# Query and key parts copied straight into the stacks, fronts of batches 1 and 2 between the first peaks

### What is the reference?

```python
def reference(x, ctx, g, Wq, bq, Wk, bk, Wv, bv, Wo, bo, wg, W, b):
    Q = layernorm(x) @ Wq.T + bq          # (8, 256, 128), as 16 heads of 8
    K, V = ctx @ Wk.T + bk, ctx @ Wv.T + bv
    attn = softmax(Q K.T / sqrt(8)) V     # by head
    x = x + tanh(g[0]) * (attn @ Wo.T + bo)
    t = layernorm(x)                      # 2048 tokens
    probs = softmax(t @ wg)
    e = argmax(probs)                     # one expert a token
    # the first 256 tokens of each expert, in order, are kept
    y = gate * (t @ W[e].T + b[e])        # 0 for tokens not kept
    return x + tanh(g[1]) * y
```

### Which lines change?

- The stack's lines are in another order: line 8 d + s of a head's 64 holds product s of dimension d, and the host orders the weights to suit. A part (128 lines x 256) then goes to one product's 16 lines by one SBUF to SBUF transfer of 64 KB, 12 a batch, in place of 6 stores to HBM and 4 loads (8 for batch 0).
- The two product places that no part fills hold a frame, zeros on the query's side and the constant of the maximum's lines on the key's; two transfers a stack put it there in place of a memset of the stack's key half on GpSimd. Peaks contract over 62 lines in place of 48, scores over 64 in place of 50.
- In batch 0 the first three query transfers are issued by ScalarE, the rest by SyncE.
- Projection, copy and split of batches 1 and 2, and batch 2's turn, move from before the first peaks (or beside them) to slots -8 to -3. The norms of batch 1 and 2 stay ahead of the slots.
- Statistics and norm of the later batches come two slots and one slot sooner; the one wait of `turn_quarter` on `kept` goes, and batch 0's `locate` and `kept` come a slot later. The input of batch 3 is loaded four slots sooner.
- Memsets move: one of the three value frames and `kept` from VectorE to GpSimd in slots -2 and -1.

```diff
-HROWS = PARTS * HD
-SROWS = HROWS + 2
 GROUP = P // 2
+HROWS = GROUP - 2
+SROWS = GROUP
...
 AT = dict(
-    statistics1=-28, norm1=-28, turn_xn=-26, xnT=-26, project_qk=-25, qk=-25,
-    part0=-24, rest=-24, part1=-23, part2=-22, store0=-23, store1=-22, store2=-21, load_stack=-19,
+    statistics1=-30, norm1=-29, turn_xn=-26, xnT=-26, project_qk=-25, qk=-25,
+    part0=-24, rest=-24, part1=-23, part2=-22, place0=-23, place1=-22, place2=-21,
...
-NEARER = {1: 8, 3: 3}
-PLACED = {("store0", 1): -9, ("store1", 1): -8, ("store2", 1): -7, ("load_stack", 1): -6,
-          ("part0", 1): -9, ("rest", 1): -9, ("part1", 1): -8, ("part2", 1): -8,
-          ("part0", 2): -6, ("rest", 2): -5, ("part1", 2): -4, ("part2", 2): -3,
-          ("store0", 2): -3, ("store1", 2): -2, ("store2", 2): -1, ("load_stack", 2): 1}
-LATE = {3: -5, 4: -1, 5: 7, 6: 15, 7: 23}
+PLACED = {("project_qk", 1): -8, ("qk", 1): -8, ("part0", 1): -8, ("rest", 1): -8, ("part1", 1): -7, ("part2", 1): -7,
+          ("place0", 1): -7, ("place1", 1): -6, ("place2", 1): -5,
+          ("turn_xn", 2): -7, ("xnT", 2): -7, ("project_qk", 2): -6, ("qk", 2): -6,
+          ("part0", 2): -5, ("rest", 2): -5, ("part1", 2): -4, ("part2", 2): -4,
+          ("place0", 2): -4, ("place1", 2): -3, ("place2", 2): -2,
+          ("norm1", 3): -4, ("locate", 0): 17, ("kept", 0): 17}
+LATE = {3: -9, 4: -1, 5: 7, 6: 15, 7: 23}
...
+        q_places = ((0, 1, 2), (3, 4), (5,))
+        k_places = ((1, 3, 5), (2, 4), (0,))
+        def put(eng, batch, part, t, product):
+            eng.dma_start(stack[batch % STACKS][product::HD, t],
+                          parts[batch % 2][:, part, t, :]).then_inc(stack_in[batch % STACKS], DMA)
...
+            def frame_stack(i):
+                for product in (PARTS, PARTS + 1):
+                    sp.dma_start(stack[i][product::HD], frame[:]).then_inc(framed[i], DMA)
+            def put_part(batch, part):
+                wait(sp, (part0_ready, part1_ready, part2_ready)[part], batch)
                 wait(sp, st_mm, batch - STACKS, UNITS, UNITS)
+                for product in q_places[part]:
+                    put(sp, batch, part, 0, product)
+                for product in k_places[part]:
+                    put(sp, batch, part, 1, product)
...
+            sp.wait_ge(frame_set, 2)
+            frame_stack(0)
             for part in range(3):
-                store_first(part, 1)
-            for part in range(3):
-                store_first(part, 0)
-            load_first(1)
-            load_first(0)
+                put_first_keys(part)
+            for part in (1, 2):
+                put_first_queries(part)
+            frame_stack(1)
...
             first_q()
+            wait(act, part0_ready, 0)
+            for product in q_places[0]:
+                put(act, 0, 0, 0, product)
             copy_xn(1)
-            copy_qk(1)
-            copy_xn(2)
-            copy_qk(2)
...
-                wait(pe, kept_ready, batch - 3 if q < 3 else batch - 2)
...
             turn_xn(1)
-            keep_busy(2)
-            project_qk(1)
-            keep_busy(2)
-            turn_xn(2)
-            keep_busy(2)
-            project_qk(2)
-            keep_busy(2)
+            keep_busy(4)
...
-        return rows.reshape(PAIRS, 2, HD, -1).transpose(2, 1, 0, 3).reshape(D, -1)
+        return rows.reshape(PAIRS, 2, HD, -1).transpose(1, 2, 0, 3).reshape(D, -1)
```

More of the change, by code:

```diff
@@ L60 @@
 TWO_ONES = 1.0019378662109375
-FRONT = ("statistics1", "norm1", "turn_xn", "xnT", "project_qk", "qk", "part0", "rest", "part1", "part2",
-         "store0", "store1", "store2", "load_stack")
-NEARER = {1: 8, 3: 3}
-PLACED = {("store0", 1): -9, ("store1", 1): -8, ("store2", 1): -7, ("load_stack", 1): -6,
[3 rows of a table removed]
-LATE = {3: -5, 4: -1, 5: 7, 6: 15, 7: 23}
+PLACED = {("project_qk", 1): -8, ("qk", 1): -8, ("part0", 1): -8, ("rest", 1): -8, ("part1", 1): -7, ("part2", 1): -7,
[5 more added lines that the diff above has]
+LATE = {3: -9, 4: -1, 5: 7, 6: 15, 7: 23}
 LATE_BIAS, LATE_WEIGHTS = 4, (10, 18)
@@ L78, in place @@
         return PLACED[work, batch]
-    return SLOTS * batch + AT[work] + (NEARER.get(batch, 0) if work in FRONT else 0)
+    return SLOTS * batch + AT[work]
 def due(slot, work):
@@ L104, in sem @@
             return es.enter_context(nc.semaphore(name))
-        qk_scr = [nc.dram_tensor(f"qk_scr{b}", (2, PARTS, HD, 2, PAIRS, SEQ), BF16, kind="Internal").ap()
-                  for b in range(NB)]
         mask_scr = [nc.dram_tensor(f"mask_scr{b}", (EXPERTS, SEQ), BF16, kind="Internal").ap() for b in range(NB)]
@@ L125, in build @@
         idle = sb("idle", [P, 512], BF16)
+        frame = sb("frame", [2 * HD, 2, PAIRS, SEQ], BF16)
         tg = sb("tg", [P, 2])
@@ L199, in build @@
         late_in = {b: sem(f"late_in{b}") for b in LATE}
-        idle_set, k0_mm, k0_ready, k0_split, k0_out = (
-            sem("idle_set"), sem("k0_mm"), sem("k0_ready"), sem("k0_split"), sem("k0_out"))
+        idle_set, k0_mm, k0_ready, k0_split = sem("idle_set"), sem("k0_mm"), sem("k0_ready"), sem("k0_split")
         wqk_in, wvo_in, we_in, pars_in, be_loaded = (
             sem("wqk_in"), sem("wvo_in"), sem("we_in"), sem("pars_in"), sem("be_loaded"))
-        parts_out = [sem("parts_out0"), sem("parts_out1")]
-        stack_in = [[sem(f"stack_in{i}_{half}") for half in range(2)] for i in range(STACKS)]
+        stack_in = [sem(f"stack_in{i}") for i in range(STACKS)]
+        frame_set, framed = sem("frame_set"), [sem(f"framed{i}") for i in range(STACKS)]
         max_in = [[sem(f"max_in{half}_{r}") for r in range(2)] for half in range(2)]
@@ L212, in build @@
         drawn, ident_ready, half_ready, const_ready = sem("drawn"), sem("ident_ready"), sem("half_ready"), sem("const_ready")
-        stack_ones, v_zero, v_ones, kept_zero = sem("stack_ones"), sem("v_zero"), sem("v_ones"), sem("kept_zero")
+        v_zero, v_ones, kept_zero = (
+            [sem(f"v_zero{i}") for i in range(3)], [sem(f"v_ones{i}") for i in range(3)], sem("kept_zero"))
         tg_ready, bias_mm, bias_ready, gbo_ready = sem("tg_ready"), sem("bias_mm"), sem("bias_ready"), sem("gbo_ready")
@@ L256, in wait @@
                 eng.wait_ge(s, count * unit)
-        def parts_landed(batch):
-            return (6 * (batch // 2 + 1) - (3 if batch % 2 == 0 else 0)) * DMA
         def stack_landed(batch):
-            return (2 * (batch // STACKS + 1) + (2 if batch % STACKS == 0 else 0)) * DMA
+            return 2 * PARTS * (batch // STACKS + 1) * DMA
+        q_places = ((0, 1, 2), (3, 4), (5,))
[3 more added lines that the diff above has]
+                          parts[batch % 2][:, part, t, :]).then_inc(stack_in[batch % STACKS], DMA)
         block = es.enter_context(nc.Block())
@@ L272, in _ @@
             sp.dma_start(x_sb[:, TILES:3 * TILES], x[:, TILES:3 * TILES]).then_inc(x_in[1], DMA)
[L274 to L302, removed]
@@ L304, in load_stack @@
-            def load_stack(batch):
-                sp.wait_ge(parts_out[batch % 2], parts_landed(batch))
-                wait(sp, st_mm, batch - STACKS, UNITS, UNITS)
[L307 to L314, removed]
+            def frame_stack(i):
+                for product in (PARTS, PARTS + 1):
+                    sp.dma_start(stack[i][product::HD], frame[:]).then_inc(framed[i], DMA)
@@ new lines, in put_part, with put_first_keys @@
+            def put_part(batch, part):
+                wait(sp, (part0_ready, part1_ready, part2_ready)[part], batch)
+                wait(sp, st_mm, batch - STACKS, UNITS, UNITS)
+                for product in q_places[part]:
+                    put(sp, batch, part, 0, product)
+                for product in k_places[part]:
+                    put(sp, batch, part, 1, product)
+            def put_first_keys(part):
+                sp.wait_ge(k0_split, (1, 3, 4)[part])
+                for product in k_places[part]:
+                    put(sp, 0, part, 1, product)
@@ L316, in load_quarter, with put_first_queries @@
+            def put_first_queries(part):
+                sp.wait_ge((part0_ready, part1_ready, part2_ready)[part], 1)
+                for product in q_places[part]:
+                    put(sp, 0, part, 0, product)
             def load_quarter(batch, q):
@@ L363, in _ @@
                 for part in range(3):
-                    b = due(slot, f"store{part}")
+                    b = due(slot, f"place{part}")
                     if b is not None and b > 0:
[L366 to L369, removed]
+                        put_part(b, part)
+                if slot in (-3, -1):
+                    frame_stack(2 if slot == -3 else 3)
                 b = due(slot, "store_mask")
@@ L403, in draw_first, with fill_frame, frame_last_values, zero_kept @@
                 nc.gpsimd.memset(minus_half[:], -0.5).then_inc(half_ready, 1)
-            def fill_ones(i):
-                nc.gpsimd.memset(stack[i][:, 1].bitcast(F32), TWO_ONES).then_inc(stack_ones, 1)
```

(59 more changed lines are left out.)

### What did one profiled run look like?

The page is one execution under the profiler, slowest core; times in us unless marked ns, Lnnn a source line. Parts: engine busy times, 40 slices in busy tenths (PEclk is TensorE's granted clock), DMA queues, the critical chain, the costliest instruction groups (busy, mean ns, idle before and its releaser), DMA issues. The chain is left out here.

```text
span 188.3 us, 4743 instructions
## 1 busy us (share of the span) xinstructions
PE 163.1 (87%) x1583; PEld 95.3 (51%) x1584; DVE 139.5 (74%) x372; ACT 103.7 (55%) x242; POOL 108.1 (57%) x212
## 2 busy tenths in 40 slices
PE   7977688878986978799989999999999999969960
PEld 2533113434543534366657666676665666736550
DVE  2889996696998489839886986997898762159593
ACT  2332045686965566756676666676776666521230
POOL 3499804075746484658669857429426642964740
PEclk9999555999998799969999999999999999999997
DMA  5566696205395617751554364213003001300002
GB/s 163 173 189 215 135 252 174 74 7 163 82 221 167 179 49 218 211 136 54 173 148 80 100 201 106 81 33 113 5 31 112 5 1 39 105 28 3 0 14 71
DMA packets 22295, 20.31 MB, mean 108 GB/s; under 512 B 2032, under 2 KB 17920, under 8 KB 22272
## 3 DMA queue, kind: packets, MB, share of 16 engines
q1 hardware_dynamic: 21368, 19.20, 37.1%
q10 hardware_dynamic: 904, 0.81, 1.4%
HBM read 12.51 MB, written 7.36 MB: 106 GB/s over the span
## 5 line engine op out<-in xcount | busy, mean ns | idle before, releaser
L860 DVE TENSOR_REDUCE negmax<-peak_ps 128x2 f32<-128x512 f32 x128 | 81.9, 683 | 20.2 <-PE peak_ps L1183 19.4
L679 ACT ACTIVATE probs<-st_ps 128x512 f32<-128x512 f32 x128 | 70.9, 593 | 31.7 <-PE st_ps L1193 31.5
L1183 PE MATMUL peak_ps<-stack 48*128 48x256 bf16 x256 | 45.6, 289 | 8.1 <-DVE negmax L860 7.0
L1193 PE MATMUL st_ps<-stack 50*128 50x256 bf16 x256 | 43.7, 283 | 0.0
L1234 PE MATMUL o_ps<-probs,vaug 128*32 128x256 f32 x512 | 36.4, 404 | 0.0
L1183 PEld LDWEIGHTS peak_ps<-stack 48*128 48x128 bf16 x256 | 18.0, 96 | 32.3 <-DVE negmax L860 18.2
L531 POOL TENSOR_TENSOR masked<-x2T,mask 128x512 f32<-128x512 f32 x24 | 27.5, 1161 | 0.2 <-DMA mask<-mask_scr 0.2
L1326 PE MATMUL y_ps<-weT,masked 128*128 128x128 f32 x176 | 24.0, 280 | 0.0
L1326 PEld LDWEIGHTS y_ps<-weT,masked 128*128 128x128 f32 x176 | 21.4, 192 | 1.7 <-issue 0.9
L1234 PEld LDWEIGHTS o_ps<-probs,vaug 128*32 128x32 f32 x512 | 13.7, 112 | 11.2 <-issue 4.5
L1193 PEld LDWEIGHTS st_ps<-stack 50*128 50x128 bf16 x256 | 18.1, 96 | 1.9 <-ACT probs L679 0.8
(11 more groups left out here) (168 smaller groups left out, 258.5 us busy)
## 6 DMA issues: line engine op xcount, KB each, us to landing
stack<-qk_scr SPq DMA_DIRECT2D x28, 192.0 KB, 4.0
qk_scr<-parts SPq DMA_DIRECT2D x16, 192.0 KB, 2.4
mask<-mask_scr SPq DMA_DIRECT2D x6, 512.0 KB, 3.8
qk_scr<-parts SPq DMA_DIRECT2D x16, 128.0 KB, 2.2
qk_scr<-parts SPq DMA_DIRECT2D x16, 64.0 KB, 1.6
x_sb<-in_x SPq DMA_DIRECT2D x6, 128.0 KB, 3.0
stack<-qk_scr SPq DMA_DIRECT2D x8, 96.0 KB, 2.4
out<-res SPq DMA_DIRECT2D x6, 128.0 KB, 2.0
```

Source lines behind the costliest of these rows:

```text
L679: nc.scalar.activation(probs[:, s], st_ps[s % 2][:], ACT.Exp, scale=SCALE).then_inc(exp_ready, 1)
L860: nc.vector.tensor_reduce(negmax[:, half, :, r, p], peak_ps[s % 2][:].rearrange("z (t k) -> z t k", t=TILES), axis=AX.X, op=ALU.max, negat ...
L1183: made = nc.tensor.matmul(peak_ps[s % 2][:, t * SEQ:(t + 1) * SEQ], stack[batch % STACKS][rows, 0, pair, t * P:(t + 1) * P], stack[batch % ...
L1193: made = nc.tensor.matmul(st_ps[s % 2][:, t * SEQ:(t + 1) * SEQ], stack[batch % STACKS][rows, 1, pair, t * P:(t + 1) * P], stack[batch % S ...
```

### How long did it take before?

| what | value |
|---|---|
| median of 3 runs | 191.44 us (190.47 to 191.54) |
| profiled execution: its own time, its span | 190.01 us, 188.3 us |
| busy over the span: TensorE, VectorE, ScalarE, GpSimd | 87%, 74%, 55%, 57% |
| DMA queue that SyncE issues to | 19.20 MB, 37.1% of 16 engines |
| a part stored to one place, 64 KB: issue to landing | 1.6 us |
| first peak matmul starts at | 15.62 us |

### What happened to the run time?

The kernel now needs 7.2% more time.

The changed kernel took 204.54 us (median of 4 runs, 203.83 to 205.8) beside 190.95 us for the kernel before on the same chip: a ratio of 1.0723, 95% interval 1.0644 to 1.0802. It is slower by 13.6 us, where 187.6 us was predicted. The profiled span grew from 188.3 to 202.1 us.

What follows compares the result with a forecast made beforehand. At the start only latency was taken to bound the kernel, with TensorE full from 100 us on. 191.4 - 2.9 + 1.2 - 1.5 = 188.2, and a small gain from shorter low-clock stretches made 187.6 us, between 184.0 and 190.8.

Steps and rivals of the forecast that it cites:

- Eleven transfers at that same pace: Before the first peak: SyncE issues eleven transfers at 0.45 us each by about 11.2 us; first peak some 2.9 us sooner.
- The halved DMA traffic is off the path: DMA traffic over the whole kernel: its halving was taken to lie off the path, so no time was counted for it.
- An earlier start shifts the whole chain: Pipeline of slots after the first peaks: an earlier start, 2.9 us at the first peak, shifts everything until TensorE fills from 100 us.
- 1.2 us of delay: Between the first peaks: projections and copies of batches 1 and 2, with VectorE busy and clock at 0.50, give back 1.2 us.
- The earlier norms take away most of 2.4 us: TensorE's waits for norms in later batches: most of 2.4 us goes; with the dropped wait, 1.5 of 3.3 us counted.
- the dropped wait on `kept` up to 0.9: TensorE's later waits: dropping this wait saves up to 0.9 us more, within the 1.5 us counted of 3.3.
- The clock: Double peak and score stages: clock low 10 us longer adds about 4 us of matmul; near 194 us with fronts; slower overall 0.10.

### Why was the prediction wrong?

The main cause is the order on SyncE's queue. The change turned ten issues a batch (six stores, four loads) into twelve SBUF to SBUF transfers that take 0.64 us each on the engine that issues them (nine in 5.96 us, 22 in 14.17 us), and SyncE issues in program order. Small loads that the pipeline waits for came to stand behind them. Three times TensorE stood still, for 5.0, 3.0 and 3.1 us, until the row maxima of a batch had landed in its stack; their load was issued 3.2, 2.8 and 2.7 us after ScalarE had made them, where 0.03 us passed at the same places before the change. In the lag between the two profiles these three places are 11.5 of 14.3 us.

That the place in the queue is the cause, and not the transfer, is shown by moves in SyncE's order with every transfer kept. Part transfers of batches 3 to 7 three slots later gave 197.9 us (204.5 with the change), and with batch 4's input loaded seven slots sooner as well it was 197.1: 7.4 of the 13.6 us. With the fronts of batches 1 to 3 all as before, the same move of the transfers was worth 12.1 us (208.2 to 196.1), and the earlier input 5.5 more: 190.6 us, level with the kernel before. The rest is a second cause, batch 3's front, which the change put three slots sooner: three slots later again, on top of the two moves, the kernel took 191.05 us (197.1 without), beside 191.13 for the kernel before. That edit moves the front's norm and its transfers at once, so the 6.1 us (2 us uncertain) belong in part to SyncE's order too.

Point by point:

- "Eleven transfers at that same pace", 0.45 us each: this is the term that was mis-sized, and it started the error. 0.45 us was the pace of transfers between SBUF and HBM. The SBUF to SBUF loads of the kernel before had 0.64 us in its own trace (two `stack<-mT` in 1.28 us at 94.71); it was there to be read. The first peak came 1.8 us sooner, not 2.9.
- "The halved DMA traffic is off the path": the bytes were, the issuing wasn't. The kernel moved 13.76 MB on this queue in place of 19.20, and its share of the 16 engines fell from 37.1 to 26.4%, while 12 x 0.64 = 7.7 us of SyncE a batch fell into three slots. The prediction never asked what else SyncE issues, and what would come to stand behind the new transfers. This step failed: moves on that queue alone gave back 7.4 of the 13.6 us, and 17.7 us with the fronts as before. The Trainium skill's page "DMA: Bandwidth & Descriptors" says, under "Issuing engines are not separate DMA queues", that the time to initiate a DMA is usually small relative to the DMA itself. Here 0.64 us to issue stood beside 2.1 us to landing, and a row of twelve made it the longer part. Its page "Perfetto Trace Analysis" names the issuing sequencer, solid with DMA slices, as one of the things that a kernel can be bound by (under "What 'DMA-bound' means"). The 14.17 us of unbroken issue are such a stretch.
- "An earlier start shifts the whole chain": no. The 1.8 us had shrunk to 0.3 by the second quarter of batch 0's peaks. TensorE was busy for all 5 us from 15 to 20 at a granted clock of 0.50 (1.2 GHz), with the projections of batches 1 and 2 in between, where it had 3.02 us of work at 0.90 before. For both fronts 1.2 us of delay was allowed; 1.8 us were lost by batch 0's last quarter, the earlier fall of the clock included. In the two repaired kernels, 190.6 and 191.05 us, none of the forecast gain showed either, though in the second the first peaks again came 1.6 us sooner.
- "The earlier norms take away most of 2.4 us", and the dropped wait on `kept` up to 0.9: in the window that these were read from, 40 to 105 us, neither wait is left. It was no gain, because longer waits took their place: over the whole span TensorE waited 3.4 us for norms before and 4.1 after. Batch 3's front came three slots sooner in the change, which the prediction overlooked; GpSimd made its norm behind the split of batch 2, and TensorE, at the turn of batch 3, waited 3.1 us, from 26.4 to 29.5 us, with peaks and scores behind it. With that front three slots later again the wait was at most 1.0 us.
- The clock, named as the way to a slower end (194 us), isn't the cause. Its condition did come true in part: the granted clock was at 0.50 from 15 to 35 us, where the kernel before had that from 19 to 32. But most of the lag of that stretch had gone by batch 3, and the kernel of 191.05 us, low from 15 to 32 us, is level with the kernel before. The mean granted clock fell from 0.94 to 0.908, but the fall near 83 us comes within the wait of 5.0 us and the one near 107 us at the end of the next wait, and the runs that took the waits away had 0.951 and 0.935 back. What the low clock adds to each wait was not measured by itself.

What stays open: why the fronts put back alone made it 3.7 us slower than the change (208.2 us). VectorE's wait for batch 4's input, 4.1 us there, is one part; a granted clock of 0.50 from 40 to 50 us came with it; and 2.3 us at batch 6's first peak were not followed. Open too is how the 6.1 us of batch 3's front divide between its norm and its transfers.

### What carries over to other kernels?

Before moving traffic to direct transfers, add up the issuing engine's time by its own rows for that kind of transfer, and list what lies behind them in its order: what such a row costs is how late it makes the smallest load that an engine waits for. Place bulk transfers behind the urgent ones in the same queue when their data has slack, and list again what they stand ahead of in the new place. Here stacks that were needed more than a batch later gave up three slots; past the first peak TensorE never waited for them, and 6.7 to 12.1 us came back, though with the change's fronts they delayed another small load (2.2 us). When a change moves several fronts, look up the new slot of every batch; the one that isn't in the change's title may be the one that waits.

### What was not expected of the hardware?

- To issue a transfer from SBUF to SBUF took SyncE the same time at every size: 0.62 us for 4 KB, 0.60 for 64 KB and 0.59 for 128 KB (medians of one issue in the kernel after; in a row one starts every 0.64 us). In the kernel before, transfers between SBUF and HBM of 64 to 512 KB took 0.36 to 0.44. The kind of transfer isn't all, though: in the kernel after, loads from HBM right behind part transfers or frames took 0.58 to 1.19 us (`x_sb` at 13.66, `ctxT` at 14.28, the mask at 103.58), and the mask's load 0.33 at 140.59, where no part transfers are issued. Why is open.
- Contracting over 62 and 64 lines in place of 48 and 50 cost nothing that shows: 298 and 287 ns a matmul beside 289 and 283, with a lower mean clock.
